# A graph layer with resident weights: the edges of tile 1 found by a count over the head of dst, gathered ahead of the check, and the pairs built behind the search

### Which function is being tuned?

```python
msgs = feat[src]
neigh = jax.ops.segment_sum(msgs, dst, num_segments=feat.shape[0])
rst = (1.0 + eps[0]) * feat + neigh
h = jnp.maximum(rst @ W1 + b1, 0.0)      # 512 -> 1024
h = h @ W2 + b2                          # 1024 -> 512
x = _layernorm(x + (h + feat), axis=-1)
```

### What does the change do?

Tile 1's window gets its first edge by a way of its own: the first 4608 elements of `dst` are loaded (`early`, 128 rows of 36), DVE counts how many lie below 125 and below 250, PE sums the counts, and DVE turns the two borders into `start` of tile 1 (`s_second`). SP loads that window straight from `src` and `dst`. POOL's gathers of tile 1, and the four of `pair_shared` between them, now stand ahead of the load of `flag` and the branch. They wait for the search to be through with the odd half (`PREP_BOUNDARY`) and for the pairs (`s_pairs`). DVE builds the pairs behind `rowidx` instead of ahead of it, in four copies instead of two, behind the tables of window 1; SP writes them in two transfers. The search for the shared edges moves ahead of the branch on DVE and PE, and `gone` comes behind it. The loads of `eps` and `b1` move behind the first two weights. Scratch is moved to rooms that are free at those times.

```diff
+EARLY = 36
 PAIRS_AFTER = 2
 
 PREP_BELOW = 2
 PREP_ROWIDX = PREP_BELOW + 1
-PREP_BOUNDARY = PREP_ROWIDX + 2 + 3 + 4
+PREP_TABLES = PREP_ROWIDX + 2
+PREP_BOUNDARY = PREP_TABLES + 3 + 4
...
+            sp.dma_start(early, dst[0:P * EARLY].rearrange("(p j) -> p j", j=EARLY)).then_inc(s_early, 16)
...
-            sp.dma_start(onepe[:, 0:1], eps.partition_broadcast(P)).then_inc(s_small, 16)
-            with nc.allow_non_contiguous_dma(reason="the bias of the hidden layer, one a partition"):
-                sp.dma_start(b1c[:, :], b1.rearrange("(c p) -> p c", p=P)).then_inc(s_small, 16)
...
+            sp.wait_ge(s_second, 1)
+            second = sp.value_load(start[0:1, 1:2], min_val=0, max_val=E - WIN)
+            for s, edges in enumerate((src, dst)):
+                sp.dma_start(win[0:SLOTS, 1, s * P:(s + 1) * P],
+                             edges[bass.ds(second, WIN)].rearrange("(k p) -> k p", p=P)).then_inc(s_second_win, 16)
             sp.wait_ge(s_dst, 64)
             for q in range(2):
                 load_weights(q)
...
-            sp.wait_ge(s_pairs, 2)
-            sp.dma_start(pairs[0:E, :].rearrange("(b q j) s -> q b (j s)", b=BLK, q=RP),
-                         both.rearrange("p (b c) -> p b c", b=BLK)).then_inc(s_pad, 16)
+            sp.dma_start(onepe[:, 0:1], eps.partition_broadcast(P)).then_inc(s_small, 16)
+            with nc.allow_non_contiguous_dma(reason="the bias of the hidden layer, one a partition"):
+                sp.dma_start(b1c[:, :], b1.rearrange("(c p) -> p c", p=P)).then_inc(s_small, 16)
+            sp.wait_ge(s_pairs, 4)
+            by_row = pairs[0:E, :].rearrange("(b q j) s -> q b (j s)", b=BLK, q=RP)
+            for (c0, c1, _), room in zip(parts, both):
+                sp.dma_start(by_row[:, c0:c1, :], room.rearrange("p (b c) -> p b c", b=c1 - c0)).then_inc(s_pad, 16)
...
-            sp.wait_ge(s_pad, 32)
+            sp.wait_ge(s_pad, 48)
             sp.wait_ge(s_start, 1)
-            sp.dma_start(win[0:SLOTS, 1, :], window_of_edges(1)).then_inc(s_win[1], 16)
...
+            pool.wait_ge(s_idx, 2)
+            pool.wait_ge(s_prep, PREP_BOUNDARY)
+            pool.wait_ge(s_pairs, 4)
+            for b in range(NB):
+                if b == PAIRS_AFTER:
+                    pool.wait_ge(s_pad, 48)
+                    pool.wait_ge(s_edge_shared, 1)
+                    for c in range(SHARED):
+                        pool.indirect_dma_start(
+                            out=pair_shared[:, c, :], out_offset=None, in_=pairs[:, :],
+                            in_offset=bass.IndirectOffsetOnAxis(ap=edge_shared[:, c:c + 1], axis=0)
+                            ).then_inc(s_pair_shared, 16)
+                for k in BATCHES[b]:
+                    gather(x, 1, k, 1, s_gather[1][b])
...
+                pool.wait_ge(s_pair_shared, 16 * SHARED)
+                for c in range(SHARED):
+                    pool.indirect_dma_start(
+                        out=shared[:, c, :], out_offset=None, in_=table[:, :],
+                        in_offset=bass.IndirectOffsetOnAxis(ap=pair_shared[:, c, 0:1], axis=0)
+                        ).then_inc(s_shared[c // 2], 16)
...
-            pool.wait_ge(s_pad, 32)
             pool.wait_ge(s_flag, 1)
             general = pool.value_load(flag[0:1, 0:1], min_val=0, max_val=1)
             with pool.If(general > 0):
...
             window_f32(0, 0, 0, True)
-            for q in range(2):
+            window_f32(1, 1, 0, True)
+            for q in range(3):
                 cut_weights(q)
-            window_f32(1, 1, 0)
-            cut_weights(2)
...
+            dve.wait_ge(s_early, 16)
+            for t in range(2):
+                dve.tensor_scalar(under[:, t, :], early, float((t + 1) * TN), None, ALU.is_lt).then_inc(s_tally, 1)
+            dve.wait_ge(s_tally, 2)
+            dve.tensor_reduce(tally, under, AX.X, ALU.add).then_inc(s_tally, 1)
+            dve.wait_ge(s_tally_pe, 1)
+            dve.tensor_copy(verdict[0:1, 4:6], y[0][0:1, 0:2]).then_inc(s_tally, 1)
+            dve.wait_ge(s_const, 5)
+            dve.wait_ge(s_tally, 4)
+            dve.scalar_tensor_tensor(out=verdict[0:1, 6:7], in0=verdict[0:1, 4:5], scalar=-float(WIN),
+                                     in1=verdict[0:1, 5:6], op0=ALU.add, op1=ALU.add).then_inc(s_tally, 1)
+            dve.wait_ge(s_tally, 5)
+            dve.tensor_scalar(start[0:1, 1:2], verdict[0:1, 6:7], 0.5, 0.0, ALU.mult, ALU.max).then_inc(s_second, 1)
...
-            dve.wait_ge(s_src, 16)
-            dve.tensor_copy(beside[:, :, :, 0], srci).then_inc(s_pairs, 1)
-            dve.tensor_copy(beside[:, :, :, 1], dsti[:, :, 0:ROW]).then_inc(s_pairs, 1)
             dve.wait_ge(s_place, 1)
...
+            assert count[0] == PREP_TABLES
+            window_tables(1, 1)
+            for s, edges in ((1, dsti[:, :, 0:ROW]), (0, srci)):
+                if s == 0:
+                    dve.wait_ge(s_src, 16)
+                for (c0, c1, _), room in zip(parts, both):
+                    beside = room.rearrange("p (b j s) -> p b j s", b=c1 - c0, s=2)
+                    dve.tensor_copy(beside[:, :, :, s], edges[:, c0:c1, :]).then_inc(s_pairs, 1)
...
-            window_tables(1, 1)
+            steps = [0]
+
+            def over(ins):
+                steps[0] += 1
+                ins.then_inc(s_over, 1)
+                dve.wait_ge(s_over, steps[0])
+
...
+            def find_shared_edges():
+                count = SHARED * (HALF + 1)
+                dve.wait_ge(s_over_pe, 1)
+                over(dve.tensor_scalar(passed, y[0][:, 0:count], iota_col[:, 0:1], None, ALU.is_le))
+                over(dve.tensor_tensor(jumped, passed, y[1][:, 0:count], ALU.mult))
+                over(dve.tensor_reduce(dst_shared[:, :], jumped.rearrange("p (c t) -> p c t", c=SHARED), AX.X, ALU.add))
+                dve.tensor_scalar(edge_shared[:, :], dst_shared[:, :], iota_col[:, 0:1], None,
+                                  ALU.add).then_inc(s_edge_shared, 1)
+
+            find_shared_edges()
...
+            pe.wait_ge(s_tally, 3)
+            pe.matmul(y[0][0:1, 0:2], ones, tally, start=True, stop=True).then_inc(s_tally_pe, 1)
...
+            pe.wait_ge(s_prep, PREP_TABLES)
+            window_T(1, True)
+            pe.wait_ge(s_place, 2)
...
-            pe.wait_ge(s_bound, 2)
-            window_T(1)
+            pe.wait_ge(s_over, SHARED_ROWS)
+            count = SHARED * (HALF + 1)
+            pe.matmul(y[0][:, 0:count], all_ones[0:1, :], scan[1][:, :, :, MARGIN:SCAN], start=True, stop=True)
+            pe.matmul(y[1][:, 0:count], all_ones[0:1, :], jump, start=True, stop=True).then_inc(s_over_pe, 1)
```

More of the change, by code:

```diff
@@ L158, in build @@
         before = raw[:, :, :, :].rearrange("p i s d -> p (i s d)")
-        below = before[:, 18 * D:18 * D + BLK * BOUNDS].rearrange("p (b n) -> p b n", b=BLK)
-        rowcmp = before[:, 20 * D:20 * D + 2 * ROW].rearrange("p (h j) -> p h j", h=2)
-        srci = before[0:RP, 21 * D:21 * D + BLK * ROW].bitcast(I32).rearrange("p (b j) -> p b j", b=BLK)
-        both = before[0:RP, 23 * D:23 * D + 2 * BLK * ROW].bitcast(I32)
-        beside = both.rearrange("p (b j s) -> p b j s", b=BLK, s=2)
-        bound_node = before[:, 27 * D:27 * D + BOUNDS]
-        rowdst = before[:, 28 * D:28 * D + 2 * ROW].bitcast(I32).rearrange("p (h j) -> p h j", h=2)
-        middle = before[0:1, 29 * D:29 * D + TILES * (QUARTERS + 1)]
-        away = before[0:1, 30 * D:30 * D + TILES * (QUARTERS + 1)]
         node = before[0:TILES, 4 * D:4 * D + 2 * WIN].bitcast(I32)
         zeros = before[:, 12 * D:12 * D + 2 * WIN]
+        other = before[:, SLOTS * D:2 * SLOTS * D]
+        below = other[:, 7 * D:7 * D + BLK * BOUNDS].rearrange("p (b n) -> p b n", b=BLK)
+        rowcmp = other[:, 11 * D:11 * D + 2 * ROW].rearrange("p (h j) -> p h j", h=2)
+        bound_node = other[:, 12 * D:12 * D + BOUNDS]
+        rowdst = other[:, 13 * D:13 * D + 2 * ROW].bitcast(I32).rearrange("p (h j) -> p h j", h=2)
+        srci = other[0:RP, 3 * D:3 * D + BLK * ROW].bitcast(I32).rearrange("p (b j) -> p b j", b=BLK)
+        parts = ((0, 3, 5 * D), (3, BLK, 9 * D))
+        both = [other[0:RP, at:at + 2 * (c1 - c0) * ROW].bitcast(I32) for c0, c1, at in parts]
+        hot_room = onehot[0:1, 1, :, :].rearrange("p k n -> p (k n)")
+        away = hot_room[:, 0:TILES * (QUARTERS + 1)]
+        middle = hot_room[:, 256:256 + TILES * (QUARTERS + 1)]
+        early = shared[:, 1, 0:EARLY].bitcast(I32)
+        under = shared[:, 1, 64:64 + 2 * EARLY].rearrange("p (t j) -> p t j", t=2)
+        tally = shared[:, 1, 160:162]
         spare = shared[:, 2:4, :].rearrange("p c d -> p (c d)")
@@ L528, in _ @@
                 pool.wait_ge(g_tab, 5)
-                for k in range(SLOTS):
-                    gather(neigh, 0, k, 0, g_again)
+                for i in range(2):
+                    for k in range(SLOTS):
+                        gather(neigh, i, k, i, g_again)
                 main(neigh)
```

(7 more changed lines are left out.)

81 lines of the change are left out of this document (26 added, 55 removed).

### What did one profiled run look like?

One profiled execution on the slowest core, in us unless ns is written; L12 is line 12 of the kernel. 1 busy time (PEld: TensorE's weight loads), 2 busy tenths in 40 slices (PEclk: granted clock), 3 DMA queues, 4 the chain that ended last, 5 costly groups with the idle time before them and its releaser, 6 DMA issues.

```text
span 1095.6 us, 17920 instructions
## 1 busy us (share of the span) xinstructions
PE 960.4 (88%) x6338; PEld 604.8 (55%) x6338; DVE 364.1 (33%) x930; ACT 253.6 (23%) x512; POOL 789.6 (72%) x819
## 2 busy tenths in 40 slices
PE   1458898999989899889989889899889899889887
PEld 1115565556646556556647546556546556546556
DVE  3523232342332332332333333332333332332332
ACT  1103122222222222222212212212212212212212
POOL 5677777777777777777777777777777777777720
PEclk9869999998999999999999999899999899999899
DMA  6876877877877877877877877877877777787730
GB/s 183 266 235 202 248 222 233 246 229 229 247 238 213 246 234 210 248 235 220 244 241 209 248 242 211 245 239 215 242 242 205 239 238 212 239 248 207 239 98 19
DMA packets 86622, 243.91 MB, mean 223 GB/s; under 512 B 18178, under 2 KB 20953, under 8 KB 86593
## 3 DMA queue, kind: packets, MB, share of 16 engines
q0 software_dynamic: 64544, 210.95, 64.8%
q1 hardware_dynamic: 22049, 32.56, 9.2%
HBM read 229.83 MB, written 13.62 MB: 222 GB/s over the span
## 4 chain that ended last, share of the span: by engine, by line
POOL 59%; issue 21%; PE 12%; DMA 5%; DVE 1%; POOLq 0%; SPq 0%; ACT 0%; DVEq 0%; ACTq 0%
POOL raw L435 59%; PE hp L1060 6%; DMA raw<-in_x_dram,idx 3%; PE acc L1095 3%; PE y L1076 2%; DMA raw<-in_src_dram 1%; DMA raw<-in_dst_dram,rowidx 1%; POOL pair_shared L467 0%; POOL shared L476 0%; POOLq L265 0%; PE tables L993 0%; DVE moments L880 0%; DVE late L876 0%; POOLq L267 0%; POOL raw L446 0%
## 5 line engine op out<-in xcount | busy, mean ns | idle before, releaser
L435 POOL DMA_INDIRECT raw<-in_x_dram,idx x800 | 777.9, 972 | 249.9 <-issue 247.0
L1095 PE MATMUL acc<-raw,onehot 128*32 128x512 f32 x2200 | 324.5, 646 | 90.1 <-DMA raw<-in_x_dram,idx 88.2
L1060 PE MATMUL hp<-rstT_hi,w_hi 128*128 128x250 f32 x800 | 232.7, 291 | 4.4 <-DVE rstT_lo L856 4.2
L1060 PE MATMUL hp<-rstT_lo,w_hi 128*128 128x250 f32 x800 | 228.7, 286 | 0.0
L1060 PE MATMUL hp<-rstT_hi,w_lo 128*128 128x250 f32 x800 | 228.4, 285 | 0.0
L861 DVE TENSOR_TENSOR hT_lo<-late,hT_hi 128x500 fp32r<-128x500 f32 x100 | 68.1, 681 | 334.3 <-ACT hT_hi L561 334.3
L556 ACT ACTIVATE late<-hp,b1c 128x250 f32<-128x250 f32 x200 | 83.0, 467 | 399.2 <-PE hp L1060 399.2
L1060 PEld LDWEIGHTS hp<-rstT_hi,w_hi 128*128 128x128 f32 x800 | 155.3, 194 | 25.6 <-ACT late L556 16.8
L1060 PEld LDWEIGHTS hp<-rstT_lo,w_hi 128*128 128x128 f32 x800 | 155.5, 194 | 20.1 <-issue 20.1
L1076 PE MATMUL y<-w_hi,hT_hi 128*125 128x512 f32 x400 | 162.5, 406 | 0.0
L1076 PE MATMUL y<-w_hi,hT_lo 128*125 128x512 f32 x400 | 160.4, 401 | 0.0
(11 more groups left out here) (103 smaller groups left out, 453.7 us busy)
## 6 DMA issues: line engine op xcount, KB each, us to landing
raw<-in_x_dram,idx POOLq DMA_INDIRECT x800, 3.7
xt<-in_x_dram SPq DMA_DIRECT2D x50, 224.0 KB
out_dram<-late SPq DMA_DIRECT2D x50, 224.0 KB
late<-in_L_gnn_W_dram SPq DMA_DIRECT2D x7, 512.0 KB, 6.4
xt<-in_x_dram SPq DMA_DIRECT2D x50, 26.0 KB
out_dram<-late SPq DMA_DIRECT2D x50, 26.0 KB
win<-pairs SPq DMA_DIRECT2D x52, 16.0 KB, 3.5
pairs<-raw SPq DMA_DIRECT2D x1, 781.2 KB
```

What stands on the lines that cost most here:

```text
L435: pool.indirect_dma_start(out=raw[:, i, k, :], out_offset=None, in_=table[:, :], in_offset=bass.IndirectOffsetOnAxis(ap=idx[:, slot, k:k + ...
L1060: mm = pe.matmul(hp[jp % 2][:, jj, :], w1[a][:, c, j * P:(j + 1) * P], rstT[b][:, half, c, :], start=(c == 0 and term == 0), stop=(c == TC ...
L1095: return pe.matmul(acc[i][q * QN:(q + 1) * QN, :], hot, rows, start=((q, k) == of_q[0]), stop=((q, k) == of_q[-1]))
```

### How fast was the old version?

| what | us |
|---|---|
| median of 3 runs | 1096.75 |
| lowest and highest of the 3 | 1094.89 and 1099.66 |
| the profiled execution's own time | 1097.57 |
| its span, first to last instruction | 1095.6 |
| PE busy, share of the span | 960.4 (88%) |
| POOL busy, share of the span | 789.6 (72%) |
| DVE busy, share of the span | 364.1 (33%) |
| ACT busy, share of the span | 253.6 (23%) |

### What was expected?

POOL's gathers bound the kernel, so two start holes set the end: 5.4 (first) + 0.4 (second) - 0.7 (copies) = 5.1 us saved, median 1096.75 to about 1091.6 us, range 1088.5 to 1095.7.

### What happened to the run time?

Run time went down by 0.92%.

| | before | after |
|---|---|---|
| median of the runs, us | 1095.82 (4 runs, 1094.62 to 1099.66) | 1086.12 (4 runs, 1085.56 to 1087.25) |
| the profiled execution's own time | 1097.57 | 1085.76 |
| its span | 1095.6 | 1084.0 |
| its mean granted clock of PE | 0.957 | 0.962 |

The ratio is 0.9908, 95% interval [0.9886, 0.993]: the change makes the kernel faster, by 9.7 us from median to median. The forecast started from 1096.75, the median of three runs; a fourth brought that of the kernel before to 1095.82. A second comparison gave the ratio 0.9908 again, [0.9885, 0.9931].

What follows compares the result with a forecast made beforehand.

Steps and rivals of the forecast that it cites:

- What bounds the kernel: POOL's row of indirect transfers about 1.25 us apart; a microsecond that tile 2 begins earlier comes off the end.
- First hole: POOL's 6.54 us ahead of the gather of `rowdst`; `rowidx` no longer waits for `src`, saving 5.4 us (4.8 to 5.8).
- the arrival of `dst`: `dst` arrived at 8.39 us; `early` ahead of it on SP's queue puts it back about 0.45 us, bounds 0 and 1.
- the cover that was named for them: DVE's 3.28 us idle between its memsets and `dst` was to hide the count's six small steps, 1.5 to 2.5 us.
- Second hole: POOL's 5.12 us ahead of tile 1's first gather; 4.71 us of flag load and branch stay, only 0.4 saved.
- the bound of 3.4 us for a hidden pause: Second hole's upper bound: 3.4 us saved if the branch's 2.97 us piece were hidden at its new place.
- the low end: Range's lower limit, 1088.5 us: 5.8 + 0.4 = 6.2 us saved, and 2 us for the median's spread.
- Feeding the two waits: POOL's new waits at tile 1 and the pairs were to hold nothing, with 2.3 and 2 us to spare.
- The rival of the late search: Weights or `rowdst` 4 us late make POOL stand 1.7 us at tile 1: 1093.3 us; 6 late, 1095.3; chance 0.12.
- The copies: DVE's 1.56 us of copies now run beside POOL's gathers and lengthen them: 0.7 us lost (0 to 1.6).
- The slower rival: Window 1's load gates DVE's search; landing at 25.3 us loses the whole gain, at 28.6 gives 1100 us; chance 0.05.
- The branch rival: The 2.97 us piece behind POOL's branch doubles at its new place, leaving 1.2 us gain: 1095.5 us; chance 0.13.

Runs made afterwards that it cites:

- after_again: The changed kernel measured once more, unchanged, in a second comparison beside the kernel before: 1085.03 us, ratio 0.9908 to the kernel before.
- drain4: The changed kernel with a POOL wait for landed gathers ahead of tile 1's last four gathers: 1091.06 us, ratio 0.9965 to the kernel before.
- drain2: The changed kernel with a POOL wait for landed gathers ahead of tile 1's last two gathers: 1090.31 us, ratio 0.9968 to the kernel before.

### Why was the prediction wrong?

**What bounds the kernel: right.** POOL's standing still in the start set the end; 9.12 us at tile 2's first gather became 9.7 us of the median, and the stretch from there to the last gather, 977.1 us before and 975.7 after, changed by less than the spread of single profiles.

**First hole: right, a term mis-sized.** 14.3 us was forecast for the gather of `rowdst`; it came at 15.58 in the first profile and at 14.19 in after_again. The term that was mis-sized is the arrival of `dst`: 0.45 us later than before was forecast, with 1 us as the bound, and 1.74 (8.39 to 10.13) and 0.35 (8.74) were measured. The timeline of PE of the changed kernel has the count of the earlier trace rows at the same length, with its start later by what DVE's row is later:

```profile
11.59 3.50 PE L1054 MATMUL tables<-all_ones,raw 125*100 125x1 f32 x20 [4.63 <-DVE raw L738]
```

The price of one issue for the early load (0.45 forecast, about 0.3 measured) fits, and the count's six steps lay in the cover that was named for them:

```profile
6.67 0.14 DVE L733 TENSOR_SCALAR start<-verdict 1x1 int32<-1x1 f32 x1
10.13 0.17 DVE L736 CAST lastf<-xt 125x5 f32<-125x5 int32 x1 [3.32 <-DMA xt<-in_dst_dram]
```

**Second hole: the step that failed.** The prediction said of the load of the flag and the branch: "The change does not take this away. It puts it behind 16 + 4 gathers, where POOL issues just as little while it branches." It booked 0.4 us; 4.66 were measured. The prediction had named a hole of under 3 us at the branch as a sign of being wrong; the hole is 0.30. The 4.71 us were read as time of the engine, but they are time of its sequencer, which costs only when the engine has nothing queued. Before, the branch waited for a flag that came when the queue had run dry; after, the flag (34.54) is old when the sequencer gets to it, with eight gathers in hand. drain4 and drain2 show how much has to be queued: four gathers, 5.0 us, cover it; two, 2.5 us, leave 1.69. A second slip is in the range. The text had the bound of 3.4 us for a hidden pause, and the low end was made without it. 5.8 + 3.4 = 9.2 us give 1087.5, and with the same 2 us for the spread the low end would have been 1085.5 and held the time.

**Feeding the two waits: right for tile 1, no room at the pairs.** Window 1 was to land at 17.9, and its conversion on ACT began at 19.69 here:

```profile
19.69 0.41 ACT L607 ACTIVATE winf<-win 16x256 f32<-16x256 int32 x1 [16.08 <-DMA win<-in_dst_dram]
```

in after_again at 17.31. The odd half was free at 28.74 (forecast 27.8), tile 1's first gather at 29.91 (30.1), `edge_shared` at 39.62 (37.9), the pairs at 40.39 (40.1). Of two microseconds to spare at the pairs none was left, and 0.16 were waited. The rival of the late search put its wait at tile 1, where there is none; the search was late for the pairs instead, by 1.7 us, of which 0.55 are PE's two small matmuls (0.8 forecast, 1.35 from DVE's step ahead of them to the one behind). A second term was left out altogether: the pairs' gathers also wait until the pairs are written. In the chain of waits that write is done 15.4 us after the issue of its last piece at 23.96,

```profile
23.96 15.39 DMA pairs<-beyond
```

at 39.35, 0.27 us ahead of `edge_shared`: a floor of the same height, by luck without a price. The rows of DVE, which answer to the end of the earlier trace rows:

```profile
27.34 0.68 DVE L769 TENSOR_SCALAR raw<-raw,boundary 100x160 f32<-100x160 int32 x2
...
28.58 0.16 DVE L772 SCALAR_TENSOR_TENSOR boundary<-boundary 100x2 f32<-100x2 f32 x1
...
34.54 0.14 DVE L816 TENSOR_SCALAR flag<-verdict 1x1 int32<-1x1 f32 x1
...
39.39 0.23 DVE L841 TENSOR_SCALAR edge_shared<-dst_shared,iota_col 128x4 int32<-128x4 f32 x1
```

The compare at line 769 waits for nothing, where before it waited 2.86 us for `rowdst`.

**The copies: wrong sign, small.** 0.7 us of longer gathers were booked and 0.38 us were saved. The copies themselves (20.95 to 22.4 us) ran beside gathers of 0.95 and 0.98 us, so they cost 0.03 at most. The first two weights, in DVE's timeline of the changed kernel

```profile
25.03 2.39 DVE L682 TENSOR_TENSOR w_lo<-late,w_hi 128x1024 fp32r<-128x1024 f32 x2
```

ran beside gathers of 0.95 us each, where the earlier trace rows had 1.99 beside the same two. One pair of rows was taken for a rule. Counted over the 810 indirect transfers of the changed kernel's trace, of the 347 that run beside a TENSOR_TENSOR of DVE 89 take more than 0.98 us, and of the 320 beside no DVE instruction at all one does (before: 84 of 337, and none of 341). So the instruction that was blamed does go with long gathers, the one of 1.61 us among them, but only in one case of four; what decides which ones stays open.

**The slower rival** (window 1 holds DVE) wanted a landing at 25.3 us or later; the latest seen was 20.1. In the changed kernel's trace `src` has landed at 19.3 and the window at 19.7; that it can't land ahead of `src`, as the prediction had it, is more than an order in which descriptors are taken says, and more than these landings show. **The branch rival** had the sign of the second hole's error the wrong way round.

### What carries over to other kernels?

Read a hole next to a branch or a load of a register by what the engine has queued when its sequencer gets there: 4.6 us of it were free with four indirect transfers (5.0 us) queued, and cost in full with none. When such a step moves, price it from zero up to its old length, and count the queued work ahead of its new place. Before crediting a hole that goes, look for what would release the next instruction then: here three floors lay within 5 us of each other, and closing one or two of them gave 0.3 to 2.1 us at tile 2 and no measurable time.

### What did the runs show of the hardware?

- POOL's sequencer read the flag 0.7 us before the first of eight gathers ahead of that read began (45.4 against 46.10).
- With nothing queued the load of one word and the taken branch took 4.6 us: 0.50 for the load, 0.2 to 0.3 for registers and branch, the rest a pause (2.97 + 0.77, 2.67 + 0.78 or 3.77 us) in which the queue of instructions moved three or four packets. With two gathers queued 1.69 us of it were left, with four nothing.
- A wait for the landing of a gather that was just issued costs 4.8 to 6.5 us of POOL (4.8, 5.35 and 6.52), four to five gathers.
- A gather takes 0.95 us beside an idle DVE (one of 320 more than 0.98), and more than 0.98 in 89 of 347 cases beside a TENSOR_TENSOR.
